# Decay differences of a chunked scan: from matmuls to broadcast rows, and two front stages in one block

### Which function is being tuned?

```python
# layer 0, before its scan
x, z = split(hidden_states @ in_proj_w)           # 2 x 1024 channels
xc = silu(causal_conv(x, 4 taps))
ssm_p = xc^T @ x_proj_w^T                         # 64 rows: dt (32), B (16), C (16)
dt_r, Bm, Cm = rmsnorm of each part
dt = softplus(dt_r @ dt_proj_w^T + dt_bias)
y = (selective_scan(xc, dt, A, Bm, Cm) + D * xc) * silu(z)
# layer 1, mixer: 128 heads of 64 channels, 8 groups of B and C
a = cumsum over the sequence of -exp(A_log) * dt  # one number per head and token
L[l, s] = exp(a[l] - a[s]) for l >= s, else 0     # decay matrix of a head
y[l] = sum over s of (C[l] . B[s]) * L[l, s] * dt[s] * x[s]  +  D * x[l]
y = rmsnorm over a group of (y * silu(z)); out = y @ out_proj_w^T
```

### Which lines change?

The mixer's differences no longer come from matmuls. `mixer_steps` writes the cumulative rows to DRAM in fp32 and builds tables with tokens on the partitions (dt, a, and -a), also by way of DRAM. In `mixer_groups` a row pair is spread to all 128 partitions by DMA (one DMA of 256 KB for each pair and sequence, three buffers). For the two blocks on the diagonal, ScalarE (Relu) or VectorE (subtract, min with 0) limits the difference to zero; the third block needs no limit. Exp then reads SBUF and writes PSUM, in two instructions (128 and 256 columns). The mask moves into the C.B tables as zeros, once a group. The output ring has one slot less (10 instead of 11).

In the first layer `scan_in_proj` and `scan_params` become `scan_front`: all of x is projected first, then z, with the 64 rows, their norms and the softplus worked in between on all engines; z is copied raw and its silu moves to `scan_out_proj`. The convolution's first tap moves from VectorE to ScalarE and the relu of the softplus the other way.

```diff
-    def diff(p, b): ...
-                        pe.matmul(gb[hh][:, P:BLK], lr[r, 1, o:o + P], lr[r, 0, o:o + SEQ], start=True, stop=False)
...
-                        pe.matmul(gb[hh][:, 0:P], lr[r, 1, o + P:o + SEQ], lr[r, 0, o + P:o + SEQ],
-                                  start=False, stop=False)
...
-                        pe.matmul(gb[hh][:, 0:2 * P], idr[:], mask[:].unsqueeze(1).to_broadcast([P, 2, P]),
-                                  start=False, stop=True).then_inc(s_seg, 1)
...
+                    if n >= 3:
+                        sp.wait_ge(s_e, 2 * (n - 2))
+                    src = acs_dram[2 * p:2 * p + 2, b * SEQ:(b + 1) * SEQ]
+                    sp.dma_start(abc[n % 3][:], src.partition_broadcast(P)).then_inc(s_row[n % 3], 16)
...
+    def by_dve(p, b):
+        return b == 3 or b == 1 and not new_out_weights(step_of(p) + 1)
...
+                    # clamp (VectorE), for each head hh of the pair
+                        dve.tensor_scalar(nd[u % 4][:, P:2 * P], src[:, 0:P], at[:, 2 * b, :], 0.0,
+                                          ALU.subtract, ALU.min)
+                        dve.tensor_scalar(nd[u % 4][:, 0:P], src[:, P:SEQ], at[:, 2 * b + 1, :], 0.0,
+                                          ALU.subtract, ALU.min).then_inc(s_cl, 1)
...
+                    # clamped (ScalarE), for each head
+                        act.activation(to[:, P:2 * P], src[:, 0:P], ACT.Relu, bias=at[:, 2 * b, :], scale=-1.0)
+                        act.activation(to[:, 0:P], src[:, P:SEQ], ACT.Relu, bias=at[:, 2 * b + 1, :], scale=-1.0
+                                       ).then_inc(s_rl, 1)
...
                 def decay(p, u):
-                    act.wait_ge(s_seg, p * U + u + 1)
-                    act.activation(gb[u % 2][:, 0:BLK], gb[u % 2][:, 0:BLK], ACT.Exp).then_inc(s_e, 1)
...
+                    act.activation(gb[u % 2][:, 2 * P:BLK], abc[(BATCH * p + b) % 3][:, hh, P:SEQ], ACT.Exp,
+                                   bias=tabs[g % 2][:, 2, 2 * b, 2 * q + hh:2 * q + hh + 1])
...
+                    act.activation(gb[u % 2][:, 0:2 * P], nd[u % 4][:], ACT.Exp, scale=1.0 if by_dve(p, b) else -1.0
+                                   ).then_inc(s_e, 1)
```

The order of TensorE in `scan_front`:

```diff
+                for n in range(NT):              # 16 half tiles of x
+                    proj(n)
+                    if n >= LAG:
+                        x_proj(n - LAG)
+                proj(NT)                         # from here the half tiles of z
+                x_proj(NT - 3)
+                x_proj(NT - 2)
+                proj(NT + 1)
+                x_proj(NT - 1)
+                proj(NT + 2)
+                sums(0)
+                sums(1)
+                proj(NT + 3)
+                proj(NT + 4)
+                done = 0
+                for n in range(NT + 5, 2 * NT):
+                    for i in range(done, min(done + 2, NT)):
+                        steps(i)
+                    done = min(done + 2, NT)
+                    proj(n)
```

More of the change, by code:

```diff
@@ L49 @@
 FC = INTER // (2 * QB)
[L50 to L53 removed]
+RING = PAIRS + 2
+C_ID, C_CAUSAL, C_BLK, C_INV, C_ONE = 0, 128, 256, 320, 321
 C_N = 322
@@ L340, in build, with scan_front @@
                     norm_stage("n2_", x, o, False, xT, True, acc)
-                mixer(nc, sem, sb, banks, I, xT, acc, cst, eps, acs_dram, yb, wogh, wogl, ymul)
+                mixer(nc, sem, sb, banks, I, xT, acc, cst, eps, acs_dram, tab_dram, yb, wogh, wogl, ymul)
             mixer_out_and_ffn(nc, sem, sb, banks, I, acc, cst, eps, yb, wogh, wogl, ymul, x_dram, out_tok)
[L345 to L363, removed]
+def scan_front(nc, sem, sb, banks, I, xT, xc, sz, dt, cst, eps, bc_dram, o):
+    R = RNK + 2 * NST
+    NT = 2 * CD
+    LAG = 3
     with ExitStack() as c:
@@ L370, in scan_in_proj @@
         cb = sb(c, "ip_cb", [P, CD])
[L371 to L448, removed]
@@ L473, in _, with load @@
             def _(sp):
-                for t, n in ((xp, "x_proj"), (dp, "dt_proj"), (db, "dt_bias0"), (lw, "ln_w0")):
-                    sp.dma_start(t[:], I[n]).then_inc(s_in, 16)
+                def load(s):
+                    if s >= 2:
+                        sp.wait_ge(s_lo, s - 1)
+                    sp.dma_start(ws[s % 2][:], I["w_in0"][s]).then_inc(s_w[s % 2], 16)
+                load(0)
+                load(1)
+                for t, n in ((cw, "conv_w0"), (cb, "conv_b0"), (xp, "x_proj"), (dp, "dt_proj"), (db, "dt_bias0"),
+                             (lw, "ln_w0")):
+                    sp.dma_start(t[:], I[n]).then_inc(s_tab, 16)
+                for s in range(2, CD):
+                    load(s)
                 sp.wait_ge(s_bcn, 2)
@@ L478, in _ @@
                 sp.wait_ge(s_out, 16)
+            @block.gpsimd
+            def _(pool):
+                for s in range(CD):
+                    q = s % 2
+                    pool.wait_ge(s_w[q], 16 * (s // 2) + 16)
+                    if s >= 2:
+                        pool.wait_ge(s_proj, 4 * (s - 1))
+                    pool.tensor_scalar(wh[q][:], ws[q][:], 1.0, 0.0, ALU.mult, ALU.add).then_inc(s_hi, 1)
+                    pool.wait_ge(s_hi, s + 1)
+                    pool.tensor_tensor(wl[q][:], ws[q][:], wh[q][:].bitcast(F32), ALU.subtract).then_inc(s_lo, 1)
@@ L480, in _ @@
             @block.tensor
             def _(pe):
[L482 to L488, removed]
-                    pe.wait_ge(s_sq, h + 1)
-                    pe.matmul(pq[h][0:R, :], cst[0:R, C_BLK:C_BLK + R], sq[:, h * HALF:(h + 1) * HALF],
-                              start=True, stop=True).then_inc(s_ss, 1)
@@ L492, in _, with proj @@
-                pe.wait_ge(s_bcn, 2)
-                for k in range(CD):
-                    for h in range(NH):
-                        n = 2 * k + h
-                        if n >= 4:
-                            pe.wait_ge(s_act, 2 * (n - 3))
-                        pe.matmul(pd[n % 4][:], dp[:, k * P:(k + 1) * P], bcn[0:RNK, h * HALF:(h + 1) * HALF],
-                                  start=True, stop=True).then_inc(s_pd, 1)
+                def proj(n):
+                    s, j = divmod(n, 4)
+                    if j == 0:
+                        pe.wait_ge(s_lo, s + 1)
+                    if n >= 3:
+                        if n - 3 < NT:
+                            pe.wait_ge(s_cv, n - 2)
+                        else:
+                            pe.wait_ge(s_sz, n - 3 - NT + 1)
+                    n0 = P * (j // 2)
+                    for k in range(KD):
+                        last = mm3(pe, pb[n % 3][:], (wh[s % 2][:, k, n0:n0 + P], wl[s % 2][:, k, n0:n0 + P]),
+                                   (xT[0][:, k, half(j % 2)], xT[1][:, k, half(j % 2)]), k == 0, k == KD - 1)
+                    last.then_inc(s_proj, 1)
@@ new lines, in x_proj, with sums @@
+                def x_proj(n):
+                    k, h = divmod(n, 2)
+                    if n == 0:
+                        pe.wait_ge(s_tab, 96)
+                    pe.wait_ge(s_sx, n + 1)
+                    i = pe.matmul(pp[h][0:R, :], xp[:, k, :], xc[:, k, half(h)], start=k == 0, stop=k == CD - 1)
+                    if k == CD - 1:
+                        i.then_inc(s_pp, 1)
+                def sums(h):
+                    pe.wait_ge(s_sq, h + 1)
+                    if h:
+                        pe.wait_ge(s_sd, h)
+                    pe.matmul(pq[0:R, :], cst[0:R, C_BLK:C_BLK + R], sq[:, half(h)], start=True, stop=True
+                              ).then_inc(s_ss, 1)
@@ new lines, in steps @@
+                def steps(n):
+                    k, h = divmod(n, 2)
+                    pe.wait_ge(s_bcn, h + 1)
+                    if n >= 2:
+                        pe.wait_ge(s_rl, n - 1)
+                    pe.matmul(pd[n % 2][:], dp[:, k * P:(k + 1) * P], bcn[0:RNK, half(h)], start=True, stop=True
+                              ).then_inc(s_pd, 1)
+                for n in range(NT):
+                    proj(n)
+                    if n >= LAG:
+                        x_proj(n - LAG)
@@ L501, in _, with taps @@
+                for i in range(done, NT):
+                    steps(i)
             @block.vector
             def _(dve):
-                for h in range(NH):
+                def taps(n):
+                    k, h = divmod(n, 2)
+                    d3 = xc[:, k, half(h)].rearrange("p (b t) -> p b t", t=SEQ)
+                    s3 = pb[n % 3][:].rearrange("p (b t) -> p b t", t=SEQ)
+                    for t in range(1, TAPS):
+                        if t == 1:
+                            dve.wait_ge(s_tap, n + 1)
+                        else:
+                            dve.wait_ge(s_ch, n * (TAPS - 2) + t - 1)
+                        i = dve.scalar_tensor_tensor(out=d3[:, :, t:], in0=s3[:, :, :SEQ - t],
+                                                     scalar=cw[:, k, TAPS - 1 - t:TAPS - t], in1=d3[:, :, t:],
+                                                     op0=ALU.mult, op1=ALU.add)
```

(167 more changed lines are left out.)

183 lines of the change are left out of this document (85 added, 98 removed).

### Where does the old version spend its time?

One profiled execution on the slowest core, in us unless ns is written; L12 is line 12 of the kernel. 1 busy time (PEld: TensorE's weight loads), 2 busy tenths in 40 slices (PEclk: granted clock), 3 DMA queues, 4 the chain that ended last, 5 costly groups with the idle time before them and its releaser, 6 DMA issues. The chain is left out here.

```text
span 2940.1 us, 37830 instructions
## 1 busy us (share of the span) xinstructions
PE 2528.7 (86%) x12700; PEld 1811.1 (62%) x12700; DVE 1871.6 (64%) x2968; ACT 1198.3 (41%) x1971; POOL 1239.5 (42%) x926
## 2 busy tenths in 40 slices
PE   6947776666524999999999999999999999978997
PEld 5611121115513777777777777777777777757996
DVE  4429999993544665565565564655664664668777
ACT  2264444442103554454454454443544544532221
POOL 2108998992001453352452453442543533441222
PEclk9959999998566999999999999999999999988999
DMA  2012020001031110010110110110110100111110
GB/s 74 20 52 65 0 90 25 0 0 58 26 143 47 42 53 23 31 46 23 38 38 23 45 38 23 45 31 24 52 31 23 52 23 31 31 52 44 44 44 29
DMA packets 47743, 116.00 MB, mean 39 GB/s; under 512 B 6560, under 2 KB 6944, under 8 KB 46560
## 3 DMA queue, kind: packets, MB, share of 16 engines
q1 hardware_dynamic: 47584, 113.91, 11.9%
HBM read 104.32 MB, written 9.57 MB: 39 GB/s over the span
## 5 line engine op out<-in xcount | busy, mean ns | idle before, releaser
L1203 POOL TENSOR_TENSOR mg_y<-mg_hT,mg_sg 128x512 f32<-128x512 f32 x128 | 176.3, 1377 | 780.1 <-DVE mg_hT L1453 780.1
L78 PE MATMUL mg_pb<-xT2h,mg_wh 128*128 128x512 f32 x1152 | 464.3, 403 | 15.3 <-POOL mg_wl L1193 15.3
L79 PE MATMUL mg_pb<-xT2l,mg_wh 128*128 128x512 f32 x1152 | 451.9, 392 | 0.0
L80 PE MATMUL mg_pb<-xT2h,mg_wl 128*128 128x512 f32 x1152 | 450.3, 391 | 0.0
L743 PE MATMUL ss_y<-ss_pr,cst 128*128 128x512 f32 x512 | 296.9, 669 | 124.4 <-POOL ss_pr L728 114.4
L1574 ACT ACTIVATE mg_gb<-mg_gb 128x384 f32<-128x384 f32 x512 | 219.8, 472 | 350.8 <-PE mg_gb L1298 349.3
L1422 DVE SCALAR_TENSOR_TENSOR mg_hT<-mg_pb,mg_cw,mg_hT 128x510 f32<-128x510 f32 (+2 forms) x432 | 318.4, 741 | 49.7 <-ACT mg_hT L1552 43.9
L728 POOL TENSOR_TENSOR ss_pr<-ss_h,ss_bc 128x512 f32<-128x512 f32 x256 | 329.0, 1289 | 39.2 <-DVE ss_h L696 28.3
L743 PEld LDWEIGHTS ss_y<-ss_pr,cst 128*128 128x128 f32 x512 | 81.3, 196 | 338.4 <-POOL ss_pr L728 330.7
L1446 DVE TENSOR_TENSOR mg_m<-mg_gb,mg_cb 128x384 f32<-128x384 f32 x512 | 260.4, 550 | 41.3 <-ACT mg_gb L1574 33.4
L78 PEld LDWEIGHTS mg_pb<-xT2h,mg_wh 128*128 128x128 f32 x1152 | 216.8, 188 | 73.9 <-issue 34.9
(11 more groups left out here) (289 smaller groups left out, 5266.0 us busy)
## 6 DMA issues: line engine op xcount, KB each, us to landing
mg_ws<-in_w_in SPq DMA_DIRECT2D x72, 512.0 KB, 3.5
ss_bc<-bc_rows SPq DMA_DIRECT2D x16, 1024.0 KB, 8.6
mg_wos<-in_w_out SPq DMA_DIRECT2D x64, 256.0 KB, 2.8
mg_lr<-acs_rows SPq DMA_DIRECT2D x512, 4.0 KB
ff_ws<-in_w SPq DMA_DIRECT2D x7, 1024.0 KB, 4.9
x<-in_x SPq DMA_DIRECT2D x16, 256.0 KB, 4.0
ip_ws<-in_w_in SPq DMA_DIRECT2D x8, 512.0 KB, 3.3
x_kept<-x SPq DMA_DIRECT2D x2, 2048.0 KB, 7.2
```

Of the source, the lines that this page charges most:

```text
L78: pe.matmul(out, lhs[0], rhs[0], start=start, stop=False)
L79: pe.matmul(out, lhs[0], rhs[1], start=False, stop=False)
L80: return pe.matmul(out, lhs[1], rhs[0], start=False, stop=stop)
L1203: pool.tensor_tensor(yb[:, p % RING, t], hT[s % 2][:, t], sg[s % 2][:, t], ALU.mult).then_inc(s_y2, 1)
```

### How long did it take before?

| | before |
|---|---|
| median of 3 runs (range) | 2942.56 us (2941.5 to 2945.29) |
| profiled execution, time / span | 2941.93 us / 2940.1 us |
| busy, share of span: TensorE matmul (PE) | 2528.7 us, 86% |
| VectorE (DVE) / ScalarE (ACT) / GpSimd (POOL) | 1871.6 us, 64% / 1198.3 us, 41% / 1239.5 us, 42% |
| moved by DMA | 116.00 MB |
| first to last matmul of `diff` on the row tile | 963.7 to 2578.7 us |

### What was predicted before the run?

The prediction took TensorE as the mixer's limit (1496 of 1500 us busy) and summed 2942 - 150 (mixer) - 45 (front) + 3 (tables, silu) = 2750 us, with 2710 to 2800 us in 8 of 10 cases.

### What happened to the run time?

Change in run time: -5.4%.

The kernel after took 2784.02 us (median of 4 runs, 2781.39 to 2787.32) against 2942.57 us before: a ratio of 0.946, 95% interval 0.9444 to 0.9477, or 158.5 us less.

The account below looks back on a forecast made before the run.

Parts of the forecast that it names:

- TensorE limits the mixer and its difference matmuls cost 190 us: Mixer: TensorE busy 1496 of 1500 us; removing 256 sets of difference matmuls can return at most about 190 us.
- The estimate of 0.65 us for those behind a turn: Mixer: time from the first difference matmul to the following product after a turn, against 0.81 us in the row shown.
- Steps with output tiles get back all of it, 3.1 us each: Mixer, 24 steps also carrying output tiles: TensorE stays the limit, 3.1 us each come back, 75 us.
- Steps with a pair alone get back 2 us, since ScalarE becomes the limit: Mixer, 32 steps: TensorE needs 15 us, ScalarE about 16 us and becomes the limit; some 2 us each, 65 us.
- The steps with B and C get 1 us back: Mixer, 8 steps: VectorE has 12 taps and the clamps and limits; 1 us each comes back.
- The mixer gives 150 us: Whole mixer: its kinds of steps together give back about 150 us.
- the light steps: Mixer, the 32 steps without output tiles or B and C: some 2 us each come back, 65 us.
- The front gives 45 of 82 us: First layer, between the last silu of z and the scan: work moved under the z projection returns 45 of 82 us.
- Longer tables and the later silu cost 3 us: Longer tables and a later silu of z add about 3 us to the kernel.
- The row transfers hide: Mixer: row transfers add 67 MB to a DMA system 11% busy; three buffers should hide their landing.
- The way to a slower kernel through late rows: Mixer: rows queued with weights land late, each of 256 sets holds TensorE a microsecond; near 2960 us, slower given 0.05.

### Why was the prediction right in its direction and 34 us too low?

The main cause of the measured gain is that the difference matmuls left TensorE, which was the limit of the mixer: with those matmuls left out and nothing put in their place the kernel took 2733.0 us for 2941.7, so they cost 208.7 us. The real change took 158.5 us off (2942.6 to 2784.0): the mixer became 132 us shorter in the trace, and the first layer's part alone took the kernel to 2911.3 us, 30.4 us less. A step of the mixer projects one pair of heads (or B and C) while it finishes the pair before; the steps come in groups of nine, and clamps are the instructions that limit a difference to zero.

- *TensorE limits the mixer and its difference matmuls cost 190 us.* Right, and a little small: 208.7 us. The distance between two starts in the timeline (0.81 us a sequence) was the right way to price them. The estimate of 0.65 us for those behind a turn was low: the timeline of the kernel before has 0.71 us there (1501.24 to 1501.95), and leaving all out gave 0.81 a sequence on average.
- *Steps with output tiles get back all of it, 3.1 us each.* Right: 30.0 to 26.7 us, 3.3 us. But only 21 of the 24 steps counted carry output tiles; the three of the first group got 1.4 to 2.9 us each. Together 76 us where 75 were forecast.
- *Steps with a pair alone get back 2 us, since ScalarE becomes the limit.* The size was near, the cause wrong. They fell from 18.7 to 15.7 us (the first of four) and 16.6 us (the others), 72 us in all where 65 were forecast. But halving the number of ScalarE's Relus left the steps 7 and 8 at 16.6 us, while GpSimd's gating of the last pair put ahead of its split of the next weights, with no work changed, brought 15.9 us and the kernel to 2760.4 us. The limit is a ring of 16.64 us through GpSimd (9 us without a pause), ScalarE's first tap and 6.6 us of VectorE, tied by a buffer with two copies. ScalarE's work was well estimated (about 16 us forecast, 15.7 to 15.9 measured) and looked like the limit, but was only next to it: it becomes the limit once the ring is shorter.
- *The steps with B and C get 1 us back.* This step failed: they became 1.8 us longer (17.9 to 19.7), and the step behind them 0.9 us. In them VectorE's clamps start while GpSimd splits weights and gates, and then end only when GpSimd's instruction does: up to 1.32 us in place of 0.28. TensorE waits 3.74 us for VectorE, and its granted clock is 0.50 for some 7 us, most of them in the step behind; that costs the step behind 1.8 us. With the second sequence's four clamps done by ScalarE the steps took 17.1 and 27.1 us, the granted clock stayed at 1.00, and the kernel took 2752.0 us, 32 us less. The forecast named the clamps among VectorE's work but no hold-up by GpSimd, and it left the step behind out.
- *The mixer gives 150 us.* It gave 132. Step by step it is 76 + 72 - 13 - 6, about 130 us, and 2 us behind the last step. The terms forecast were 75 + 65 + 8, so the 18 us that are missing against 150, and more, lie in the B and C steps and the ones behind them (27 us); the light steps gave 7 more than forecast.
- *The front gives 45 of 82 us.* The mechanism was right, the size was not: the scan started 28.2 us earlier. The last z projection now ends some 43 us later than it did (the last copy of z at 168.4 us, ScalarE's last silu of z at 125.1 before). The forecast had 31 of these, 25 us of small matmuls in TensorE's line and one wait of 6. In the trace these small matmuls are busy for 35 us, and the waits are 1.4 us. Behind the last copy of z 10 us remain, and 82 - 43 - 10 leaves the 28: eight adds of 1.2 us are not hidden. With three of them put ahead, the scan started 4.3 us earlier, 3.4 of them by the adds; the kernel took 2780.9 us, which is within the noise of 2784.0.
- *Longer tables and the later silu cost 3 us.* They cost 7.4 us: 5.3 in the stage that makes the tables, 2.1 behind the scan. How much of either is the tables or the silu was not tried by itself.
- *The row transfers hide.* Right: they land in 3.3 us, and no engine waits for them in the mixer, with the DMA share up from 0.11 to 0.26. The way to a slower kernel through late rows did not come about. (Its 2960 us come out if each of the 256 sets holds TensorE for a microsecond in place of what the matmuls cost; a microsecond beyond that cost, as forecast, would add 256 us to the mixer of before.)

The misses lie one way: 18 us in the mixer, 17 in front and 4 in the tables, less 2 us that the feed-forward part gained, are the 37 us between 2750 and the profiled execution's 2787.3. Only the light steps, 7 us better than forecast with another limit than the one named, kept the time from ending later; that is luck.

### What carries over to other kernels?

Where one engine is busy for 99% of a stage, the distance between the starts of the instructions to be taken out says about what can come back (0.81 us a sequence in both here); a run with them left out shows it before the replacement is written. What the replacement costs shows in the steps where the slack was small, and there it is not the engine with the largest sum of work that decides but the ring of hand-overs that closes last: follow one buffer round until it comes back to the same instruction, and look for work in the ring that could stand elsewhere in its engine's order. A short VectorE instruction from SBUF to SBUF should not be placed where GpSimd works: in all 27 cases here in which one began beside a running GpSimd instruction, it ended only behind that instruction.

### What did the runs show of the hardware that was not expected?

A VectorE TENSOR_SCALAR of 128x128 fp32, SBUF to SBUF, took 0.27 to 0.29 us with GpSimd idle (347 of them) and 0.90 us on average, up to 1.33, when it overlapped a GpSimd instruction (37 of them). It is all or nothing: the nine that had started before the GpSimd instruction, and one in its last 3 ns, kept 0.27 to 0.28 us; the 27 that started behind its start ended 81 to 84 ns after its end. A VectorE SCALAR_TENSOR_TENSOR of 128x512 with two inputs in SBUF took 0.74 us alone and 2.1 to 2.2 us when it started 0.8 us into a GpSimd TENSOR_TENSOR of 128x1024 (2.4 us).

In the seven steps with B and C that also finish a pair, TensorE waited 3.7 to 3.8 us for VectorE, and around the end of that wait its granted clock fell to 0.50 (1.2 GHz), for 3.4 us in the first of them and 6.8 us in the others (1463.9 to 1470.7 in the group shown); projection matmuls then started 0.43 us apart. In the kernel in which that wait was 1.7 us, the granted clock stayed at 1.00 (2.4 GHz) through all groups, and they started 0.23 us apart.

ScalarE's Relu of 128 columns with a bias from a tile took 0.39 us, 0.29 us from start to start. The Trainium skill, in ScalarE: Activation LUTs, section What ACT_TABLE_LOAD costs, gives 280 ns + 0.833 ns a column with such a bias and 93 ns of overlap, an estimate of 387 and 294 ns here; the trace agrees.
